# Roots of two layer norms moved from ScalarE to GpSimd, as a power, in a transformer layer on eight cores

**Profiler page.** The page is one execution under the profiler, slowest core; times in us unless marked ns, Lnnn a source line. Parts: engine busy times, 40 slices in busy tenths (PEclk is TensorE's granted clock), DMA queues, the critical chain, the costliest instruction groups (busy, mean ns, idle before and its releaser), DMA issues.

```text
span 908.8 us, 17551 instructions; the slowest of 8 cores (874.2 to 908.8 us)
## 1 busy us (share of the span) xinstructions
PE 800.6 (88%) x5808; PEld 385.5 (42%) x5808; DVE 619.5 (68%) x838; ACT 586.0 (64%) x821; POOL 365.9 (40%) x265
## 2 busy tenths in 40 slices
PE   0797899998993467878889999999999999999998
PEld 0343444443452456533333444444444444444343
DVE  2467976776575869487887756868668687687522
ACT  1479887876784567666777776677666776767300
POOL 1122333231355546076777734443343444344100
PEclk9999888887896555798999999999999999999999
DMA  8972443432145993278874532342423325242791
GB/s 182 195 153 57 104 82 93 96 77 53 35 83 113 146 165 86 71 155 182 188 183 137 169 114 82 124 121 81 151 82 126 118 83 157 77 144 77 211 367 59
DMA packets 80936, 113.06 MB, mean 124 GB/s; under 512 B 7728, under 2 KB 56880, under 8 KB 80592
## 3 DMA queue, kind: packets, MB, share of 16 engines
q1 hardware_dynamic: 62752, 83.48, 30.1%
q0 software_dynamic: 15072, 25.23, 18.5%
q10 hardware_dynamic: 3024, 3.24, 1.1%
HBM read 116.15 MB, written 29.39 MB: 160 GB/s over the span
## 4 chain that ended last, share of the span: by engine, by line
PE 44%; DVE 4%; issue 4%; DMA 3%; ACT 2%; SPq 0%; DVEq 0%; ACTq 0%
PE PA L957 22%; PE PB L305 16%; PE PT L940 3%; PE PA L305 3%; DVE ghi L991 2%; DMA out<-xe 2%; DMA xe<-res 2%; ACT ghi L1077 1%; DVE att L1042 1%; ACT att L1083 1%; DVE hm L1035 0%; DVE yq L995 0%; ACT glo L1074 0%; ACT ix L1059 0%; ACT hidA L1071 0%
## 5 line engine op out<-in xcount | busy, mean ns | idle before, releaser
L1104 POOL TENSOR_TENSOR ghi<-ghi,glo 128x512 f32<-128x512 f32 x128 | 181.9, 1421 | 237.1 <-ACT ghi L1077 237.0
L305 PE MATMUL PB<-xnT,w1t 128*128 128x512 bf16 x768 | 181.4, 379 | 3.5 <-DVE hm L1035 3.5
L393 POOL TENSOR_TENSOR sv<-sv,bmean 128x1024 f32<-128x1024 f32 (+1 forms) x33 | 62.6, 1914 | 191.7 <-DVE bvar L442 191.7
L1059 ACT ACTIVATE ix<-PB,b1i 128x512 bf16<-128x512 f32 x96 | 65.9, 686 | 104.5 <-PE PB L305 81.5
L1035 DVE SCALAR_TENSOR_TENSOR hm<-PB,b1s,ix 128x512 int32<-128x512 f32 x96 | 72.1, 751 | 79.8 <-ACT ix L1059 75.6
L991 DVE SCALAR_TENSOR_TENSOR ghi<-hm,ghi 128x512 f32<-128x512 int32 x128 | 120.7, 943 | 0.0
L957 PE MATMUL PA<-w2t,hidA 128*128 128x512 bf16 x496 | 118.1, 379 | 0.0
L305 PEld LDWEIGHTS PB<-xnT,w1t 128*128 128x128 bf16 x768 | 74.7, 98 | 95.1 <-issue 5.8
L995 DVE SCALAR_TENSOR_TENSOR yq<-glo,ghi 128x512 int32<-128x512 f32 x128 | 95.3, 745 | 0.2
L1074 ACT ACTIVATE glo<-ix,cg 128x512 f32<-128x512 bf16 x128 | 90.9, 710 | 0.3
L1077 ACT ACTIVATE ghi<-ix,cg 128x512 f32<-128x512 bf16 x128 | 90.8, 710 | 0.0
(11 more groups left out here) (115 smaller groups left out, 1185.9 us busy)
## 6 DMA issues: line engine op xcount, KB each, us to landing
w2t<-w2b SPq DMA_DIRECT2D x98, 256.0 KB, 3.0
xr<-xm SPq DMA_DIRECT2D x16, 512.0 KB, 8.5
w2b<-w POOLq DMA_DIRECT2D x16, 512.0 KB, 6.9
w1t<-w POOLq DMA_DIRECT2D x8, 1024.0 KB, 12.7
xe<-xm SPq DMA_DIRECT2D x32, 256.0 KB, 4.0
res<-att SPq DMA_DIRECT2D x32, 256.0 KB, 4.5
w2big<-w2b SPq DMA_DIRECT2D x14, 512.0 KB, 10.8
vw<-v_s SPq DMA_DIRECT2D x32, 192.0 KB, 4.3
```

The lines of the kernel that those rows point to most:

```text
L305: ins = pe.matmul(ps1(g), w1t[:, (i // 4) * 4096 + kc * 512 + (i % 4) * 128:(i // 4) * 4096 + kc * 512 + (i % 4 + 1) * 128], xnT[:, kc * T ...
L393: gp.tensor_tensor(s, s, m.unsqueeze(2).broadcast_to([np_, H, D]), ALU.subtract).then_inc(p_c, 1)
L1059: a.activation(ix[g % 3][:], ps1(g), AF.Identity, bias=b1i[:, g % FC:g % FC + 1], scale=1.0).then_inc(f_ix, 1)
L1104: gp.tensor_tensor(ghi[g % 3][:], ghi[g % 3][:], glo[g % 3][:], ALU.subtract).then_inc(f_dg, 1)
```

**Old kernel.**

| | us |
|---|---|
| time, median of 3 runs | 895.76 (894.84 to 897.05) |
| profiled execution, span of the slowest core (core 5) | 908.8 |
| spans of the cores in it | 874.2 to 908.8 |
| PE busy on the slowest core | 800.6 (88%) |
| VectorE busy | 619.5 (68%) |
| ScalarE busy | 586.0 (64%) |
| GpSimd busy | 365.9 (40%) |

**Computes.**

```python
def _ln(x, g, b, eps=1e-05):
    mu = mean(x, axis=-1); var = mean(square(x - mu), axis=-1)
    return (x - mu) * rsqrt(var + eps) * g + b

xn = _layernorm(x)                                   # x: (4, 4096, 1024), f32
q  = _ln(silu(xn @ Wq).reshape(B, L, 16, 64), q_g, q_b)
kv = silu(xn @ Wkv)
k  = _ln(kv[..., :1024].reshape(B, L, 16, 64), k_g, k_b)
v  = kv[..., 1024:]
wp = silu(xn @ Wwin + bwin)                          # width and sharpness of the window
...                                                  # attention over 17 neighbours, soft mask
att = silu(out @ Wout)
ffn = quantised(pwl_gelu(quantised(xn @ w1 + b1)) @ w2 + b2)
x = x + att + ffn
```

**Change tried.** The roots of the projections leave ScalarE. GpSimd raises (variance + eps) to the power -0.5 itself, for the tiles of x (`x_dev`) and for the pairs (`brs`), so that VectorE's reciprocals go; VectorE adds eps in a small operation of its own. GpSimd waits for the mean (`p_mean`), subtracts it from the first unit of the pair, waits for the variance, takes the power, and then subtracts the mean from the second unit. The step at which the power for a tile of x stands moves from lag 7 to lag 9.

```diff
-        dev_at = steps(7, {16: 38})
+        dev_at = steps(9, {16: 37})
 # GpSimd
-                for b in range(17):
+                def x_dev(t):
+                    np_ = rows_of(xo[t])
+                    gp.wait_ge(x_mv, t + 1)
+                    if t >= 2:
+                        gp.wait_ge(x_n, t - 1)
+                    gp.tensor_tensor(xrs[t % 2][0:np_, :], xst[t % 2][0:np_, 13:14], half[0:np_, :], ALU.pow
+                                     ).then_inc(x_sd, 1)
+                def centre(b, k):
+                    ...
+                    gp.tensor_tensor(s, s, m.unsqueeze(2).broadcast_to([np_, H, D]), ALU.subtract).then_inc(p_c, 1)
+                for t in range(4):
+                    x_dev(t)
+                for i in range(NU):
+                    for k in dev_at[i]:
+                        x_dev(k)
+                    if i not in ends:
+                        continue
+                    b = ends[i]
+                    np_, w = shape_of(b)
+                    gp.wait_ge(p_mean, b + 1)
+                    centre(b, 0)
                     gp.wait_ge(p_var, b + 1)
-                    for k, u in enumerate(pairs[b]):
...
-                        gp.tensor_tensor(s, s, m.unsqueeze(2).broadcast_to([np_, H, D]), ALU.subtract).then_inc(p_c, 1)
+                    gp.tensor_tensor(brs[b % 2][0:np_, 0:w], bvar[b % 2][0:np_, 0:w],
+                                     half[0:np_, :].broadcast_to([np_, w]), ALU.pow).then_inc(p_sd, 1)
+                    if len(pairs[b]) == 2:
+                        centre(b, 1)
 # VectorE: x_stats, x_norm
-                    v.bn_aggr(st[:, 12:14], st[:, 0:12]).then_inc(x_mv, 1)
+                    vraw.step(v.bn_aggr(st[:, 12:14], st[:, 0:12]))
+                    vraw.join(v)
+                    v.tensor_scalar(st[:, 13:14], st[:, 13:14], 1.0 / 65536.0, 1e-5 / 65536.0, ALU.mult, ALU.add
+                                    ).then_inc(x_mv, 1)
-                    vraw.step(v.reciprocal(xrs[t % 2][0:np_, :], xsd[t % 2][0:np_, :]))
 # VectorE: variance, scale
-                    vraw.step(v.tensor_scalar(me, bsum[b % 2][0:np_, 0:w], 1.0 / D, None, ALU.mult))
-                    vraw.join(v)
+                    v.tensor_scalar(me, bsum[b % 2][0:np_, 0:w], 1.0 / D, None, ALU.mult).then_inc(p_mean, 1)
+                    v.wait_ge(p_mean, b + 1)
-                    v.scalar_tensor_tensor(bvar[b % 2][0:np_, 0:w], bssq[b % 2][0:np_, 0:w], 1.0 / D, m2,
-                                           ALU.mult, ALU.subtract).then_inc(p_var, 1)
+                    vraw.step(v.scalar_tensor_tensor(bvar[b % 2][0:np_, 0:w], bssq[b % 2][0:np_, 0:w], 1.0 / D, m2,
+                                                     ALU.mult, ALU.subtract))
+                    vraw.join(v)
+                    v.tensor_scalar(bvar[b % 2][0:np_, 0:w], bvar[b % 2][0:np_, 0:w], 1e-5, None, ALU.add
+                                    ).then_inc(p_var, 1)
-                    vraw.step(v.reciprocal(brs[b % 2][0:np_, 0:w], bsd[b % 2][0:np_, 0:w]))
-                    vraw.join(v)
 # ScalarE
-                def x_dev(t):
...
-                    a.activation(xsd[t % 2][0:np_, :], xst[t % 2][0:np_, 13:14], AF.Sqrt, bias=cex[0:np_, :],
-                                 scale=1.0 / 65536.0).then_inc(x_sd, 1)
-                    if i - 1 in ends:
...
-                        a.wait_ge(p_var, b + 1)
-                        a.activation(bsd[b % 2][0:np_, 0:w], bvar[b % 2][0:np_, 0:w], AF.Sqrt, bias=cep[0:np_, :],
-                                     scale=1.0).then_inc(p_sd, 1)
-                    for k in dev_at[i]:
-                        x_dev(k)
```

More of the change, by code:

```diff
@@ L140, in build_nc @@
         p_ssq = sem("p_ssq")
+        p_mean = sem("p_mean")
         p_var = sem("p_var")
@@ L212, in build_nc @@
         bvar = [at("bvar%d" % i, SM + 1024 + 128 * i, [128, 32], F32) for i in range(2)]
-        bsd = [at("bsd%d" % i, SM + 1280 + 128 * i, [128, 32], F32) for i in range(2)]
         brs = [at("brs%d" % i, SM + 1536 + 128 * i, [128, 32], F32) for i in range(2)]
@@ L222, in build_nc @@
         mskt = at("mskt", SM + 3200, [128, 16], F32)
-        cep = at("cep", SM + 3264, [128, 1], F32)
+        half = at("half", SM + 3264, [128, 1], F32)
         qgs = at("qgs", SM + 3296, [128, 1], F32)
@@ L227, in build_nc @@
         kbs = at("kbs", SM + 3392, [128, 1], F32)
-        cex = at("cex", SM + 3424, [128, 1], F32)
         wtmp = at("wtmp", LO, [128, E], F32)
@@ L384, in _ @@
                 gp.memset(cg1[:], -47.75)
-                gp.memset(cex[:], 1e-5 / 65536.0)
-                gp.memset(cep[:], 1e-5).then_inc(s_set, 1)
-                for b in range(17):
-                    gp.wait_ge(p_var, b + 1)
-                    for k, u in enumerate(pairs[b]):
-                        np_ = rows_of(units[u][1])
-                        s = heads(sv[ln_of[u] % 4], np_)
-                        m = bmean[b % 2][0:np_, 16 * k:16 * k + 16]
-                        gp.tensor_tensor(s, s, m.unsqueeze(2).broadcast_to([np_, H, D]), ALU.subtract).then_inc(p_c, 1)
+                graw.step(gp.memset(half[:], -0.5))
+                graw.join(gp)
+                def x_dev(t):
[6 more added lines that the diff above has]
+                def centre(b, k):
+                    u = pairs[b][k]
+                    np_ = rows_of(units[u][1])
+                    s = heads(sv[ln_of[u] % 4], np_)
+                    m = bmean[b % 2][0:np_, 16 * k:16 * k + 16]
+                    gp.tensor_tensor(s, s, m.unsqueeze(2).broadcast_to([np_, H, D]), ALU.subtract).then_inc(p_c, 1)
[10 more added lines that the diff above has]
+                    centre(b, 0)
+                    gp.wait_ge(p_var, b + 1)
+                    gp.tensor_tensor(brs[b % 2][0:np_, 0:w], bvar[b % 2][0:np_, 0:w],
+                                     half[0:np_, :].broadcast_to([np_, w]), ALU.pow).then_inc(p_sd, 1)
+                    if len(pairs[b]) == 2:
+                        centre(b, 1)
                     if b >= 1:
@@ L441, in variance @@
                     v.wait_ge(p_ssq, ln_of[pairs[b][-1]] + 1)
-                    v.scalar_tensor_tensor(bvar[b % 2][0:np_, 0:w], bssq[b % 2][0:np_, 0:w], 1.0 / D, m2,
-                                           ALU.mult, ALU.subtract).then_inc(p_var, 1)
+                    vraw.step(v.scalar_tensor_tensor(bvar[b % 2][0:np_, 0:w], bssq[b % 2][0:np_, 0:w], 1.0 / D, m2,
[3 more added lines that the diff above has]
+                                    ).then_inc(p_var, 1)
                 def scale(b):
-                    np_, w = shape_of(b)
                     v.wait_ge(p_sd, b + 1)
-                    vraw.step(v.reciprocal(brs[b % 2][0:np_, 0:w], bsd[b % 2][0:np_, 0:w]))
-                    vraw.join(v)
                     for k, u in enumerate(pairs[b]):
@@ L541, in _ @@
                     a.dma_start(out=dst[:], in_=src).then_inc(s_const, 16)
-                a.wait_ge(s_set, 1)
-                x_dev(0)
-                x_dev(1)
                 x_out(0)
-                x_dev(2)
                 x_out(1)
-                x_dev(3)
                 x_out(2)
                 x_out(3)
-                a.wait_ge(s_set, 2)
+                a.wait_ge(s_set, 1)
                 for i in range(NU + 5):
@@ L576, in _ @@
                         a.activation(wtmp[:, 512:1024], wtmp[:, 0:512], AF.Tanh, scale=0.5).then_inc(w_th, 1)
-                    if i - 1 in ends:
-                        b = ends[i - 1]
-                        np_, w = shape_of(b)
-                        a.wait_ge(p_var, b + 1)
-                        a.activation(bsd[b % 2][0:np_, 0:w], bvar[b % 2][0:np_, 0:w], AF.Sqrt, bias=cep[0:np_, :],
-                                     scale=1.0).then_inc(p_sd, 1)
-                    for k in dev_at[i]:
-                        x_dev(k)
                     for k in turn_at[i]:
```

**Forecast.** PE, level with VectorE and ScalarE in the projections, was taken to lose 17.0 us waiting for ScalarE's PSUM copies; some 12 won gave 895.8 - 12 = 884 us, with 8 chances in 10 between 877 and 895.

**Outcome.** Run time went up by 7.0%.

| | before | after |
|---|---|---|
| time, median | 896.4 us (894.8 to 898.9) | 958.7 us (956.8 to 959.5) |
| ratio after to before | | 1.0698 (1.0669 to 1.0727) |
| period of three units on core 0, steady part | 12.57 us | 16.65 us |
| first score product on core 0 (the projections are over) | 259.1 us | 325.2 us |
| power of 128x32 on GpSimd, mean of one | none | 5.5 us |

What follows compares the result with a forecast made beforehand.

Steps and rivals of the forecast that it cites:

- PE waits for PSUM behind ScalarE's roots, and that these waits close: Projections, core 0, 28 to 290 us: PE waits 17.0 us for ScalarE's copies queued behind roots and table loads; most should close.
- some 12 of 17.0 us are won, for 884 us: Sum for the projections: some 12 of PE's 17.0 us of waits won, later stages only moving forward, 895.8 - 12 = 884 us.
- VectorE becomes the next limit: Projections, steady part: VectorE, busy 27.34 of 30 us, hardly gains and limits PE to winning little more than its waits.
- a 128x32 piece at the subtraction's rate is far under 1 us, and up to 2 or 3 us hide: GpSimd's power between its two 1.9 us subtractions: unpriced, far under 1 us at their rate; up to 2 or 3 us should hide.
- GpSimd is idle most of the period: Projections: GpSimd is idle most of the period, given as a reason that up to 2 or 3 us of power should hide.
- The stated way to a slower time: Power of 5 us or more per pair holds second subtraction, VectorE's scaling and every period; 17 pairs, about 903 us; slower 0.13.
- normalising x stays at 2.2 us: VectorE's normalising of x in the projections: takes 2.2 us because it overlaps GpSimd's subtractions, and that may stay.

**Why the prediction was wrong.**

The main cause of the 62 us is the length of the power of the heads on GpSimd. 128x32 of it take 5.5 us, and they stand between VectorE's mean and VectorE's scaling, in a chain that closes on itself once in three units; the period of three units grew from 12.57 to 16.65 us. With the power cut to one column (the other 31 left at 1.0) and everything else kept, the kernel took 888.7 us instead of 958.7; with the heads' roots back on ScalarE, and GpSimd's old order with them, it took 889.9.

- **That PE waits for PSUM behind ScalarE's roots, and that these waits close:** borne out with a short power. With the power cut to one column, PE's waits for ScalarE on core 0, up to the first score product, went from 26.0 to 6.6 us, and ScalarE from 27.21 to 20.23 us busy in 30. With the full power they closed too (that for xn's copy from 5.4 to 0.7 us), but there PE waited 46.3 us for VectorE instead. The trace of the kernel before puts a table load at 1283 ns, two of them per pair. The Trainium skill's page "ScalarE activation tables: per-element evaluation and per-set limits", section "What a function is on this engine", puts two functions of different table sets one load of 1283 ns apart; the trace agrees.
- **That some 12 of 17.0 us are won, for 884 us:** near in size with a short power, but not shown in its cause. With a power of one column and all else kept, the kernel took 0.9893 (0.9872 to 0.9914) of the time before, which is 0.0107 x 896.4 = 9.6 us. With only x's roots moved and the heads' table loads left on ScalarE, busy 28.16 us of 30, the ratio was 0.9888, as good a gain. So the closeness to 12 is in part luck: no run shows that these microseconds come from the heads' loads. This term isn't what made the forecast fail.
- **That VectorE becomes the next limit:** right for a short power. With the power of one column its busy time in 30 us went from 27.34 to 28.27 us, and PE waited for it 6.0 and 5.9 us where it had not before; with the full power it fell to 22.04, because VectorE waited.
- **That a 128x32 piece at the subtraction's rate is far under 1 us, and up to 2 or 3 us hide:** this is the step that failed. The rate of the subtraction, 1.9 us for 1024 columns, says nothing of a power. Powers of 1, 16 and 32 columns took 0.63, 2.98 and 5.50 us, 0.157 us a column, some 80 times the subtraction's 0.0019. Nor do 3 us hide: with 16 of the 32 columns, 2.98 us, the kernel was still 2.1% slower than before (917.5 us, ratio 1.0134 to 1.0294), and the period was 14.12 us. Powers of 0.63 us did hide; one of 2 us was not run.
- **That GpSimd is idle most of the period:** true, and beside the point. The power didn't fill GpSimd (19.72 of 30 us); it lengthened a chain. With VectorE's scaling moved behind its next two sums, and the same power, the wait for it fell from 3.19 to 0.93 us, which took the period from 16.65 to 14.39 us and the time to 928.1 us.
- **The stated way to a slower time, a power of 5 us or more that holds the second subtraction and the scaling, for 903 us:** its mechanism is what happened, its size was far off: a net loss of 7 us was named, and 62 came. The sum doesn't fit its own words either: a microsecond more than was won in each of 17 pairs is 17 us, so 913 and not 903. The period grew by 4.1 us, since the chain counts the whole wait (3.19 us in each period), and the power also pushes the second subtraction onto the scaling of the two tiles, which then takes 3.85 us instead of 2.36.
- **That normalising x stays at 2.2 us:** wrong on a side line, in the good direction: 0.81 us after the change, because the power for x is ready long before and `xn` no longer falls on a subtraction. Moving only x's roots made the kernel 1.1% faster (889.9 us).

What the order on GpSimd costs by itself, with the mean signalled ahead and the variance `bvar` at 1.64 us instead of 0.19, was not run apart. With the one-column power, which keeps that order, the kernel was still 1.1% faster than before, so it isn't the cause of the loss. How much more would be won without it stays open. An estimate of its bound: with the one-column power the period was 12.37 us, and with only x's roots moved, where PE was busy 29.84 of 30 us, it was 11.84; that leaves 0.53 us a period, some 9 us over 17 pairs.

**What to carry to other kernels.**

An engine's rate for one operation is no price for another: where no row prices the new operation, the chance of a slow one has to be wide, and the chain that it would enter has to be added up for several lengths of it. Idle time of an engine hides new work only if nobody waits for it; here every microsecond of power cost about 12 to 16 us over 17 pairs, although GpSimd was idle a third of the time. A change in two parts is worth splitting by the size of the operation: moving x's roots alone, as powers of one column, gained 1.1%; with the heads' powers of 32 columns added the kernel lost 7%.

**What the runs showed of the hardware.**

- A power on GpSimd costs 0.157 us a column beside a fixed part of about 0.47 us, for 128 partitions (0.63, 2.98 and 5.50 us for 1, 16 and 32 columns). Fewer partitions made it no cheaper: 16x16 took 3.90 us against 2.98 for 128x16. The three pieces of 16 partitions do not follow the line (2.55, 1.66 and 3.90 us for 1, 8 and 16 columns), and why stays open. On the same engine a subtraction costs 0.0019 us a column. The page "GPSIMD Engine Reference" of the Trainium skill, section "Engine selection", sends elementwise addition and multiplication to VectorE because GpSimd is about 2 times slower; no run here puts one operation on both engines.
- VectorE's `bvar`, 128x32 with two inputs, takes 0.19 us alone and 1.64 while GpSimd subtracts: in the period shown of the kernel after it ends at 137.53, the subtraction at 137.48. VectorE's `xn`, the normalising of a tile of x, took 2.20 us beside the subtractions in the kernel before, and 0.81 us during the power, which occupies GpSimd for 5.42 us. The Trainium skill's page "GPSIMD Engine Reference", section "Specifications", has GpSimd's SBUF interfaces shared with VectorE, with contention for VectorE instructions that read two SBUF inputs or run in a two-port mode. The trace agrees for `bvar` beside the subtraction (1.64 against 0.19 us); the power did not hold `xn` up.
